# Router top-k of a cross-attention and expert block: the second search's keys by halves, float maxima, one-step index lists, and rounds written out

**Profile.** One profiled execution on the slowest core, in us unless ns is written; L12 is line 12 of the kernel. 1 busy time (PEld: TensorE's weight loads), 2 busy tenths in 40 slices (PEclk: granted clock), 3 DMA queues, 4 the chain that ended last, 5 costly groups with the idle time before them and its releaser, 6 DMA issues.

```text
span 498.6 us, 9533 instructions
## 1 busy us (share of the span) xinstructions
PE 458.0 (92%) x3225; PEld 410.8 (82%) x3225; DVE 309.2 (62%) x824; ACT 213.0 (43%) x523; POOL 189.0 (38%) x174
## 2 busy tenths in 40 slices
PE   8899365589999999999999999999999999999992
PEld 7787254478999899889998899999899989999992
DVE  3898798767466556654755575557545754664450
ACT  2488696013255244423542454244425523442330
POOL 3433300070281437225631645082518143813332
PEclk9999755579999999999999999999999999999997
DMA  8965752035051715072425334342615181503131
GB/s 285 358 234 162 261 229 120 1 88 169 23 83 27 210 41 79 14 205 53 76 68 143 65 65 132 78 76 53 185 36 86 33 210 33 86 15 39 23 42 21
DMA packets 35666, 52.44 MB, mean 105 GB/s; under 512 B 3009, under 2 KB 28994, under 8 KB 35138
## 3 DMA queue, kind: packets, MB, share of 16 engines
q1 hardware_dynamic: 22400, 34.37, 20.9%
q0 software_dynamic: 12288, 17.08, 19.9%
q10 hardware_dynamic: 962, 0.80, 0.5%
HBM read 35.17 MB, written 16.92 MB: 104 GB/s over the span
## 4 chain that ended last, share of the span: by engine, by line
PE 83%; DVE 8%; ACT 2%; DMA 2%; issue 1%; POOL 1%; SPq 0%; DVEq 0%; POOLq 0%; ACTq 0%
PE wide L877 36%; PE bank L868 35%; PE bank L702 4%; DVE over L1121 2%; PE wide L788 2%; PE bank L763 2%; DMA x_all<-in_x_dram 2%; ACT ysb L573 2%; DVE floor L1134 1%; PE bank L843 1%; DVE cand L1116 1%; DVE reached L1128 1%; PE bank L827 1%; PE bank L914 1%; POOL out_dram L491 1%
## 5 line engine op out<-in xcount | busy, mean ns | idle before, releaser
L877 PE MATMUL wide<-w2hi,hhi 128*128 128x256 f32 x504 | 145.4, 289 | 0.0
L491 POOL DMA_INDIRECT out_dram<-ysb,sidx x64 | 102.2, 1596 | 111.6 <-ACT ysb L655 95.1
L877 PE MATMUL wide<-w2hi,hlo 128*128 128x256 f32 x504 | 142.4, 283 | 0.0
L877 PE MATMUL wide<-w2lo,hhi 128*128 128x256 f32 x504 | 142.1, 282 | 0.0
L642 ACT ACTIVATE hraw<-bank 128x512 f32<-128x512 f32 (+1 forms) x136 | 77.5, 571 | 128.4 <-PE bank L868 124.5
L483 POOL DMA_INDIRECT xg<-xn_rows,gidx x64 | 65.1, 1017 | 157.1 <-issue 89.5
L1283 DVE CAST hhi<-hraw 128x512 fp32r<-128x512 f32 (+1 forms) x136 | 58.2, 428 | 86.8 <-ACT hraw L642 82.0
L877 PEld LDWEIGHTS wide<-w2hi,hhi 128*128 128x128 f32 x504 | 95.3, 189 | 3.6
L877 PEld LDWEIGHTS wide<-w2lo,hhi 128*128 128x128 f32 x504 | 95.0, 189 | 3.4
L877 PEld LDWEIGHTS wide<-w2hi,hlo 128*128 128x128 f32 x504 | 94.9, 188 | 0.0
L1285 DVE TENSOR_TENSOR hlo<-hraw,hhi 128x512 fp32r<-128x512 f32 (+1 forms) x136 | 90.4, 665 | 4.7
(11 more groups left out here) (175 smaller groups left out, 463.4 us busy)
## 6 DMA issues: line engine op xcount, KB each, us to landing
raw<-in_w_dram SPq DMA_DIRECT2D x16, 1024.0 KB
xn_rows<-x_all SPq DMA_DIRECT2D x4, 1060.0 KB, 4.0
raw<-in_x_turned_dram SPq DMA_DIRECT2D x8, 512.0 KB, 8.7
x_all<-in_x_dram SPq DMA_DIRECT2D x8, 512.0 KB, 10.6
out_dram<-x_all SPq DMA_DIRECT2D x8, 512.0 KB, 4.1
xg<-xn_rows,gidx POOLq DMA_INDIRECT x64, 3.2
out_dram<-ysb,sidx POOLq DMA_INDIRECT x64
ctxT<-in_ctx_turned_dram ACTq DMA_DIRECT2D x1, 256.0 KB, 3.6
```

Of the source, the lines that this page charges most:

```text
L491: pool.indirect_dma_start(out=out_rows, out_offset=at, in_=ysb[g][:, i, :], in_offset=None, compute_op=ALU.add).then_inc(rows_added, 16)
L877: t = pe.matmul(y_tile(g, i, last), hh[s % 4][:, at:at + P], w[:, j, :], start=(j == 0 and m == 0 and (alone or i % 2 == 0)), stop=(j == H ...
```

**Old kernel.**

| what | us |
|---|---|
| median of 3 runs | 500.22 |
| the profiled execution | 500.31 |
| its span, first to last instruction | 498.6 |
| TensorE busy | 458.0 (92%) |
| VectorE busy | 309.2 (62%) |
| ScalarE busy | 213.0 (43%) |
| GpSimd busy | 189.0 (38%) |

**Task.**

```python
x = x + xattn(layernorm(x), ctx_1024, Wq, bq, Wk, bk, Wv, bv)     # softmax over 64 keys
def ffn(x, gate_w, w1, w2):                                       # x: 4 x 1024 x 256
    cap = int(2.0 * T / E)                                        # 256 tokens an expert
    probs = softmax(einsum('BTC,CE->BTE', x, gate_w), axis=-1)
    top_p, top_idx = jax.lax.top_k(transpose(probs, (0, 2, 1)), cap)
    xin = take_along_axis(x[:, None], top_idx[..., None], axis=2)
    h = gelu(einsum('BElC,ECH->BElH', xin, w1))
    y = einsum('BElH,EHC->BElC', h, w2) * top_p[..., None]
    return zeros((B, T, C)).at[b_idx, top_idx].add(y)
x = x + ffn(layernorm(x), gate_w, w1, w2)
```

**Modification.** It does five things. (1) `reached` becomes float32 and lies by batch, expert, candidate, so that the 8 values of a maximum are neighbours; `cand` and the counts in PSUM lie by candidate, batch, expert. (2) The last maximum of the first search is written as 32-bit integers straight into `found`, and that of the second into `last_bits`. (3) The key of the second search is made for each half by itself, and the first search's last operations, this preparation and the second search's first operations are written in one interleaved order; the rounds are written out, without loop and register. (4) The first one-hot is made in two halves of 4 tokens each, and TensorE starts on the first. (5) `index_list` is two operations: (product + the partition's offset) times a mask `own` (1 where the columns belong to the partition's batch, else 0), then a maximum over the four batches, written as integers.

```diff
-        cand = sb("cand", [P, B, KT + 1, E], I16)
+        cand = sb("cand", [P, 2, KT + 1, HB, E], I16)
-        reached = sb("reached", [P, B, KT + 1, E], I16)
+        reached = sb("reached", [P, B, E, KT + 1], F32)
...
-            return bank[h][:, 0:HB * (KT + 1) * E].rearrange("p (b n) -> p b n", b=HB)
+            return bank[h][:, 0:HB * (KT + 1) * E].rearrange("p (k b e) -> p k b e", b=HB, e=E)
...
+            pool.memset(own[:], 0.0).then_inc(own_set, 1)
+            pool.wait_ge(own_set, 1)
+            for b in range(B):
+                at = slice(b * SL, (b + 1) * SL)
+                pool.memset(own[at, b], 1.0).then_inc(own_set, 1)
+                pool.memset(own_base[at, :], float(b * T)).then_inc(own_set, 1)
...
-                            t = pe.matmul(counts(h)[:, b, E:], onesb[:], over[:, h * HB + b, c, :],
+                            t = pe.matmul(counts(h)[:, 1:, b], onesb[:], over[:, h * HB + b, c, :].rearrange("p (k e) -> p k e", e=E),
...
-                pe.wait_ge(onehot_ready, e + 1)
+                pe.wait_ge(onehot_ready, 1 if first else e + 2)
                 for c in range(TC):
+                    if first and c == TC // 2:
+                        pe.wait_ge(onehot_ready, 2)
...
             def compare(h, b, n):
...
-                    half(cand, h)[:, b, 1:].unsqueeze(1).to_broadcast([P, TC, KT, E]), ALU.is_ge).then_inc(over_ready[h][b], 1)
+                    cand[:, h, 1:, b].unsqueeze(1).to_broadcast([P, TC, KT, E]), ALU.is_ge).then_inc(over_ready[h][b], 1)
...
-                dve.scalar_tensor_tensor(out=half(reached, h).rearrange("p b k e -> p b (k e)"), in0=counts(h),
-                                         scalar=float(CAP), in1=half(cand, h).rearrange("p b k e -> p b (k e)"),
+                dve.scalar_tensor_tensor(out=half(reached, h).rearrange("p b e k -> p k (b e)"),
+                                         in0=counts(h).rearrange("p k b e -> p k (b e)"), scalar=float(CAP),
+                                         in1=cand[:, h].rearrange("p k b e -> p k (b e)"),
                                          op0=ALU.is_ge, op1=ALU.mult).then_inc(reached_ready[h], 1)
...
-            def raise_floor(h, n):
+            def raise_floor(h, n, to=None):
                 dve.wait_ge(reached_ready[h], n + 1)
-                dve.tensor_reduce(half(floor_, h), half(reached, h).rearrange("p b k e -> p b e k"), AX.X,
+                dve.tensor_reduce(half(floor_ if to is None else to, h), half(reached, h), AX.X,
                                   ALU.max).then_inc(floor_ready[h], 1)
...
-                with dve.Fori(0, (ROUNDS - 1) // UR) as q:
...
+            def rounds(n0):
+                for r in range(ROUNDS - 1):
+                    half_round(0, r, n0 + r, n0 + r)
+                    half_round(1, r, n0 + r, n0 + r + 1)
...
-                for b in range(B):
-                    at = slice(b * SL, (b + 1) * SL)
-                    dve.tensor_scalar(gidx[at, :], bank[3][at, b * NB:(b + 1) * NB], float(b * T), None,
-                                      ALU.add).then_inc(gidx_ready, 1)
+                dve.scalar_tensor_tensor(out=own_tok[:].rearrange("p l b -> p b l"),
+                                         in0=bank[3][:, 0:B * NB].rearrange("p (b l) -> p b l", b=B), scalar=own_base[:, 0:1],
+                                         in1=own[:], op0=ALU.add, op1=ALU.mult).then_inc(own_ready, 1)
+                dve.wait_ge(own_ready, e + 1)
+                dve.tensor_reduce(gidx[:], own_tok[:], AX.X, ALU.max).then_inc(gidx_ready, 1)
```

More of the change, by code:

```diff
@@ L1170, in end_half_1, with above @@
-            def end_half_1(last):
-                keep_reached(1, last)
-                raise_floor(1, last)
-                dve.wait_ge(floor_ready[1], last + 1)
+            def rounds(n0):
+                for r in range(ROUNDS - 1):
+                    half_round(0, r, n0 + r, n0 + r)
+                    half_round(1, r, n0 + r, n0 + r + 1)
+            def above(h):
+                dve.wait_ge(floor_ready[h], ROUNDS)
+                dve.tensor_tensor(half(above_found, h), half(upper, h),
+                                  half(found, h).unsqueeze(2).to_broadcast([P, HB, TC, E]), ALU.subtract).then_inc(above_ready[h], 1)
@@ new lines, in with_lower, with second_key @@
+            def with_lower(h):
+                dve.wait_ge(above_ready[h], 1)
+                dve.scalar_tensor_tensor(out=flat(half(above_found, h)), in0=flat(half(above_found, h)), scalar=float(2 ** BITS),
+                                         in1=flat(half(lower, h)), op0=ALU.mult, op1=ALU.add).then_inc(above_ready[h], 1)
+            def second_key(h):
+                dve.wait_ge(above_ready[h], 2)
+                dve.tensor_scalar(flat(half(key, h)), flat(half(above_found, h)), float(2 ** BITS - 1), -1.0, ALU.min,
+                                  ALU.max).then_inc(key_ready[h], 1)
@@ L1178, in _ @@
             for h in range(2):
-                dve.memset(counts(h)[:, :, 0:E], float(T))
+                dve.memset(counts(h)[:, 0], float(T))
             dve.wait_ge(bits_ready, ROUNDS + 1)
-            dve.wait_ge(key_parts, 1)
-            dve.tensor_copy(flat(key[:]), flat(upper[:])).then_inc(key_ready, 1)
-            dve.wait_ge(key_ready, 1)
-            def both_parts():
-                dve.tensor_scalar(flat(lower[:]), flat(prob[:].bitcast(I32)), 2 ** BITS - 1, None,
-                                  ALU.bitwise_and).then_inc(key_parts, 1)
@@ L1210, in _ @@
-            dve.wait_ge(key_ready, 2)
-            bisect(ROUNDS)
+            dve.wait_ge(upper_ready, 1)
+            dve.tensor_copy(flat(key[:]), flat(upper[:])).then_inc(key_ready[0], 1)
+            try_bits(0, 0, 0)
+            try_bits(1, 0, 0)
+            dve.wait_ge(key_ready[0], 1)
+            for b in range(HB):
+                compare(0, b, 0)
+            for b in range(HB - 1):
+                compare(1, b, 0)
+            dve.tensor_scalar(flat(lower[:]), flat(prob[:].bitcast(I32)), 2 ** BITS - 1, None,
+                              ALU.bitwise_and).then_inc(lower_ready, 1)
@@ new lines, in _ @@
+            rounds(0)
+            keep_reached(0, ROUNDS - 1)
+            compare(1, HB - 1, ROUNDS - 1)
+            raise_floor(0, ROUNDS - 1, found)
+            dve.memset(half(floor_, 0), 0).then_inc(cleared[0], 1)
+            dve.wait_ge(lower_ready, 1)
+            above(0)
+            with_lower(0)
+            keep_reached(1, ROUNDS - 1)
+            second_key(0)
+            raise_floor(1, ROUNDS - 1, found)
+            dve.wait_ge(cleared[0], 1)
+            try_bits(0, 0, ROUNDS)
@@ new lines, in _ @@
+            dve.memset(half(floor_, 1), 0).then_inc(cleared[1], 1)
+            dve.wait_ge(key_ready[0], 2)
+            compare(0, 0, ROUNDS)
+            above(1)
+            compare(0, 1, ROUNDS)
+            with_lower(1)
+            dve.wait_ge(cleared[1], 1)
+            try_bits(1, 0, ROUNDS)
+            second_key(1)
+            shift_found()
+            dve.wait_ge(key_ready[1], 1)
+            compare(1, 0, ROUNDS)
+            rounds(ROUNDS)
+            keep_reached(0, 2 * ROUNDS - 1)
@@ L1213, in place_chosen @@
+            compare(1, HB - 1, 2 * ROUNDS - 1)
+            raise_floor(0, 2 * ROUNDS - 1, last_bits)
+            keep_reached(1, 2 * ROUNDS - 1)
+            raise_floor(1, 2 * ROUNDS - 1, last_bits)
             def place_chosen(i, lo, hi):
```

94 lines of the change are left out of this document (34 added, 60 removed).

**Outcome.** Faster: a run takes 1.0% less time than it did.

The changed kernel takes 496.02 us, the median of 22 runs (493.82 to 523.39), beside 502.0 us of the kernel before in the same comparison (22 runs, 500.08 to 509.46). The ratio of the two is 0.9898, with a 95% interval from 0.988 to 0.9915: about 1.0% faster. The profiled executions differ by 0.9%, which lies in that interval: 495.94 us (span 494.2) against 500.31 (span 498.6), 4.4 us less where the prediction had 4.83.

What follows compares the result with a forecast made beforehand. VectorE's selection chain, about 59 to 99 us, was taken as the bound ahead of TensorE's expert matmuls. Gains of 1.33 + 0.88 + 0.18 + 1.49 + 0.39 + 0.56 = 4.83 us gave 495.4 us as median, range 493.9 to 497.9.

Steps and rivals of the forecast that it cites:

- 1 and 3: In the searches: floor reduces over neighbouring floats gain 1.33 us; written-out rounds gain 0.88 (register work) and 0.18 (branch).
- 2: In the searches: reached writing floats 32 bytes apart costs between nothing and 0.09 us each; taken at nothing.
- Reached at 0.28 or 0.37 decides 2: Sign in the searches: the length of reached, 0.28 or 0.37 us, would tell whether its write in steps costs time.
- rival A: In VectorE's selection: the write in steps costs what the read saved, 1.66 us back, 497.1 us; chance 0.28.
- 4: Between the searches: last reached of half 0 to the second search's first falls from 5.36 to 3.87 us, gaining 1.49.
- 5: Ends of the searches: 0.1 us at the first's start, 0.29 at the second's end.
- 6: First index list: one-hot in halves gains 0.26 us, two operations instead of four 0.30; sum 0.56, by the bad end 0.04.
- The clock: TensorE's clock rise in the shifted program: taken at nothing, up to 1.5 us either way, both ends in the range.
- the early case: TensorE's clock rises in the first burst, so work there runs at twice the pace: up to 1.5 us less.
- B: In the searches: TensorE's counts become the bound through the layout in steps, 497.0 to 497.9 us; chance 0.11.
- C: In VectorE's selection: over loses its packed rate, 0.23 us more for each of 40, 504.6 us; chance 0.06.

Runs made afterwards that it cites:

- e2: The changed kernel with float reached written side by side and read by floor in steps of 64 bytes; 499.0 us profiled, searches 11.73 and 11.72 us.
- e3: The changed kernel with the rounds in a loop again, two to a turn, round number in a register; 496.8 us, 0.9929 of the kernel before.
- e4: The changed kernel with the same operations between the searches, halves side by side instead of interleaved; that stage took 4.84 us instead of 4.09.
- e5: The changed kernel with the first list's one-hot in one piece and TensorE waiting for all of it; 497.17 us, 0.9907 of the kernel before.
- e9: The changed kernel with the wait for own ahead of the first one-hot and six w1 remainders after the other experts' places; 498.77 us, 0.9938 of before.
- e1: The changed kernel with reached as 16-bit integers instead of floats, still in rows of eight; 502.7 us, 1.0047 of the kernel before.
- e10: The changed kernel with reached as 16-bit integers in rows 32 bytes apart; one run for its profile, reached took 0.70 us.
- e8: The changed kernel without TensorE's 20 turns behind the first list; first full matmul 12.78 us after the gather, clock rise at 113.40.
- e7: The changed kernel with 8 more unread turns on TensorE ahead of the first list; 497.72 us, 0.9921 of the kernel before.

**Why the prediction was right.**

The forecast of 4.83 us for the profiled execution came out as 4.40, and the place, VectorE's chain in the selection, was right. By its steps the difference is 0.02 less in the searches, 0.22 less between them, 0.17 less at the ends, 0.21 less at the list, and 0.19 more in two places put at nothing. Part of the agreement is luck: two misses cancel in the searches, and two larger ones behind the first gather (below).

- **1 and 3 (float reduces, rounds written out): right in the sum.** 1.33 + 0.88 + 0.18 = 2.39 were put down; the two searches gave 1.17 + 1.20 = 2.37. e2 and e3 split them: 1.10 for the layout, for which 1.33 was put down, and 1.19 for the loop, for which 1.06 was. These two misses cancel.
- **2 (the write at nothing): nearly right, and wrong in its sign of proof.** "Reached at 0.28 or 0.37 decides 2" fell: it took 0.386, as the upper bound had it (0.09 more), and cost 0.02 in each half-round, some 0.3 us in the two searches. The length of an operation was not the question; the distance to the next one's start was, and that went only from 0.20 to 0.22. Where floor follows reached at once, at a search's end, the 0.10 is paid: 89.45 to 89.88 is 0.43, where the same step took 0.33 before.
- The Trainium skill's rule on lines (Advanced Engine Details and Errata, SBUF Cachelines) agrees with the reads, 0.271 side by side against 0.362 and 0.369 in steps, and with the write of floats as far as its length goes, 0.386 against 0.284. The sum that the rule gave for the write, rival A's, did not come.
- **4 (between the searches): mis-sized, 1.49 put down, 1.27 measured.** The working left out the two memsets of floor, which are in VectorE's row: found to above 0.37 instead of 0.33, cand to over 0.32 instead of 0.26. The reduce behind half 1's reached came 0.06 late as well, since it waits for the write's tail. The rest, 0.06, are hundredths at the other steps. The waits went as forecast, and e4 shows that the order makes them go.
- **5 (ends): 0.39 put down, 0.22 measured.** The start gave 0.07 of 0.10; the end 0.15 of 0.29. The tail of the last write took 0.10, and from the last reduce to the operation that needs it went 0.42 (89.88 to 90.30) where the working comes to 0.32; two further semaphores are waited for there, and no run tests whether they are the cause. That half 1's reached came 0.05 sooner gave a little back.
- **6 (first list): 0.56 put down, 0.35 measured.** Halves 0.19 (e5) less 0.07 to 0.08 for the wait on `own` (e9, e5), in place of 0.26; two operations 0.24 in place of 0.30, as own_tok, with two inputs, takes 0.28 and not 0.20.
- **Left out: 0.14** from mask to in_block, which goes with the loop (e3).
- **The clock: taken at nothing, and this came out by luck.** It rose in the first burst, the early case of the prediction, and gave what that case had: the first pieces start 6.03 us after the gather (95.80 to 101.83) where they started 7.53 after it, 1.5 us less. From there to the first full matmul it then took 6.64 us instead of 5.19, and most of that is two hand-overs from TensorE to ScalarE (1.81 for 1.12, and 2.86 for 2.56 with the matmuls between) which the prediction doesn't have; the rest, 0.46, lies between the pieces and the next turns, with a wait of 0.18 for VectorE in it. So 12.67 for 12.72 is a gain and a loss that cancel, and not a clock without effect: with the early clock and short hand-overs e1, e3 and e10 have 10.85 to 11.11. Nor is the early rise shown to come from the change: e2 and e4, whose edits leave TensorE's program alone, have it 7 us after the gather, as the kernel before.
- **Rivals.** A: the write's time is there, but mostly hidden. B: the counts took 1.07, and VectorE has no idle time inside a search. C: over stayed at 0.39.

**What to carry to other kernels.**

Cost a changed layout by the distance from an instruction to the next one that needs it, not by the instruction's own length: here a strided read was paid at once (0.09 of 0.09), and a strided write of floats lay beside the next operation as long as that read something else (0.02 of 0.10). The type has to be tried too: 16-bit values written in steps held up even an operation that does not read them (e1). In a chain of dependent small operations count every instruction in the row, the memsets too. A register made up in a loop costs at each use (0.13 us here), so short loops on a bound engine are worth writing out. Where a stage comes out as long as before, look at its parts before calling something in it free: a gain and a loss may have cancelled.

**What was not expected.**

- Single 16-bit values written in steps took 0.70 to 0.73 us for 128 x 128 (e1, e10), floats 0.39, and the former hold back the next operations as well (over starts 0.34 after reached instead of 0.22 and takes 0.60 instead of 0.39). Why the two types differ so much no run shows.
- From the first gather to the first full matmul the profiles have one of two lengths: 12.56 to 12.78 us (before, the change, e2, e4 to e8) or 10.85 to 11.11 (e1, e10, e3); e9 had 12.14. Two things make them up. One is the clock: it rises 1.2 to 2.7 us after the gather (the change, e1, e3, e5 to e7, e9, e10) or some 7 us and more after it (before, e2, e4, e8), and the first pieces start 5.6 to 6.1 or 7.3 to 7.7 us after the gather. The other is two hand-overs from TensorE to ScalarE. The difference between the change and e1, which both have the early clock, lies in these.

ScalarE in the changed kernel, and then in e1:

```profile
104.89 0.38 ACT L678 ACTIVATE xhi<-bank 128x256 fp32r<-128x256 f32 x1 [3.12 <-PE wide L717]
...
107.82 1.09 ACT L657 ACTIVATE hraw<-bank 128x512 f32<-128x512 f32 x2 [2.27 <-PE bank L931]
```

```profile
110.98 0.38 ACT L678 ACTIVATE xhi<-bank 128x256 fp32r<-128x256 f32 x1 [2.42 <-PE bank L717]
...
112.75 0.60 ACT L657 ACTIVATE hraw<-bank 128x512 f32<-128x512 f32 x1 [1.11 <-issue]
```

In e1 each result is taken up when its own matmuls are through; in the change the first waits until the second is through too, and then both are done back to back. From the turns to the pieces' next matmuls that is 1.81 for 1.13, and from there to the first full matmul 2.86 for 1.71: 1.83 in all. What makes the signals come together is open; no kernel here could set it. That the edits do is not shown: beside e1 the kernel before alone took about 498.5, 500.2 and 502.1 us in different executions, steps of about the same size. The 1.83 is four tenths of what this change earned.
